# A transformer block with experts: scaled identities, down-weight loads and output statistics are emitted at other places

**Profile.** One profiled execution on the slowest core, in us unless ns is written; L12 is line 12 of the kernel. 1 busy time (PEld: TensorE's weight loads), 2 busy tenths in 40 slices (PEclk: granted clock), 3 DMA queues, 4 the chain that ended last, 5 costly groups with the idle time before them and its releaser, 6 DMA issues.

```text
span 3287.1 us, 31913 instructions; the slowest of 8 cores (3272.4 to 3287.1 us)
## 1 busy us (share of the span) xinstructions
PE 2531.2 (77%) x11570; PEld 1124.9 (34%) x11570; DVE 1218.8 (37%) x2430; ACT 526.8 (16%) x474; POOL 504.3 (15%) x550
## 2 busy tenths in 40 slices
PE   2654554541129999999999999499999999999994
PEld 1221121210114444444444444244444444444442
DVE  5565656555442222222222222522222222222225
ACT  2523425070211001001001001010010010010010
POOL 0000000000002222222222222022222222222220
PEclk9976877775559999999999999699999999999996
DMA  7000000000106876876876877468768768768772
GB/s 162 1 0 0 0 0 0 1 0 2 17 0 65 79 68 66 80 67 67 78 68 65 80 74 67 84 65 77 71 65 77 71 65 77 71 65 78 74 69 66
DMA packets 626057, 179.43 MB, mean 55 GB/s; under 512 B 618608, under 2 KB 619760, under 8 KB 625904
## 3 DMA queue, kind: packets, MB, share of 16 engines
q0 software_dynamic: 621344, 160.55, 51.6%
q1 hardware_dynamic: 4560, 16.84, 1.5%
HBM read 329.48 MB, written 8.39 MB: 103 GB/s over the span
## 4 chain that ended last, share of the span: by engine, by line
PE 69%; DVE 15%; ACT 8%; issue 4%; DMA 3%; DVEq 2%; ACTq 0%; SPq 0%; POOLq 0%
PE py L912 20%; PE pg L847 11%; PE pu L862 11%; PE py L847 9%; PE py L862 9%; ACT tanb L393 6%; DVE uwide L469 3%; DMA wdb<-wd 2%; PE pq L319 2%; PE pq L338 1%; DVEq L62 1%; DVE bnb L153 1%; DVE argb L387 1%; DMA x<-x 1%; PE psc L402 1%
## 5 line engine op out<-in xcount | busy, mean ns | idle before, releaser
L912 PE MATMUL py<-hpr,wdb 128*128 128x512 bf16 x3168 | 718.2, 390 | 50.1 <-DVE hpr L884 40.2
L912 PEld LDWEIGHTS py<-hpr,wdb 128*128 128x128 bf16 x3168 | 314.6, 100 | 447.5 <-issue 98.9
L847 PE MATMUL pg<-xm_fm,wgb 128*128 128x512 bf16 x1728 | 394.2, 381 | 3.0 <-DVE cwb L807 3.0
L862 PE MATMUL pu<-xm_fm,wub 128*128 128x512 bf16 x1728 | 390.6, 379 | 0.0
L833 POOL DMA_DIRECT2D wgb<-wg x176 | 155.3, 882 | 1494.3 <-DVE x L576 811.8
L930 DVE SCALAR_TENSOR_TENSOR yfm<-py,yfm 128x1024 f32<-128x1024 f32 x128 | 156.8, 1225 | 509.1 <-PE py L912 502.1
L876 DVE TENSOR_TENSOR t1b<-sgb,pu 128x1024 bf16<-128x1024 bf16 x108 | 131.9, 1222 | 547.8 <-PE pu L862 547.8
L872 ACT ACTIVATE sgb<-pg 128x1024 bf16<-128x1024 f32 x108 | 110.5, 1023 | 1360.2 <-PE pg L847 1360.2
L847 PE MATMUL py<-xm_fm,wgb 128*128 128x512 bf16 x1440 | 325.5, 379 | 0.0
L862 PE MATMUL py<-xm_fm,wub 128*128 128x512 bf16 x1440 | 325.5, 379 | 0.0
L402 PE MATMUL psc<-tanb,vspb 128*16 128x512 bf16 x512 | 154.6, 431 | 188.6 <-ACT tanb L393 188.5
(11 more groups left out here) (115 smaller groups left out, 1266.1 us busy)
## 6 DMA issues: line engine op xcount, KB each, us to landing
wgb<-wg POOLq DMA_DIRECT2D x176, 256.0 KB, 4.8
wub<-wu POOLq DMA_DIRECT2D x176, 256.0 KB, 4.8
wdb<-wd POOLq DMA_DIRECT2D x128, 352.0 KB, 7.1
x<-x SPq DMA_DIRECT2D x4, 2048.0 KB, 26.8
out<-osc SPq DMA_DIRECT2D x16, 512.0 KB, 2.6
wgb<-wgs POOLq DMA_DIRECT2D x22, 256.0 KB, 4.8
wub<-wus POOLq DMA_DIRECT2D x22, 256.0 KB, 4.7
wdb<-wds POOLq DMA_DIRECT2D x16, 352.0 KB, 6.5
```

The costliest lines, as they stand in the source:

```text
L847: last = e.matmul(gb[:, gg * 512:(gg + 1) * 512], wgb[sl][:, c * 128:(c + 1) * 128], xm_fm[:, c * T + tof + gg * 512: c * T + tof + (gg + ...
L862: last = e.matmul(ub[:, gg * 512:(gg + 1) * 512], wub[sl][:, c * 128:(c + 1) * 128], xm_fm[:, c * T + tof + gg * 512: c * T + tof + (gg + ...
L912: last = e.matmul(pbank[pyn][:, gg * 512:(gg + 1) * 512], wdb[sl][:, ic * 128:(ic + 1) * 128], hpr[:, ic * TH + gg * 512: ic * TH + (gg + ...
```

**Starting point.**

| | before |
|---|---|
| time, median of 3 runs | 3288.86 us (3287.19 to 3408.44) |
| profiled execution, its own time | 3288.66 us |
| its span, slowest core | 3287.1 us |
| TensorE matmul busy | 2531.2 us (77%) |
| VectorE busy | 1218.8 us (37%) |
| ScalarE busy | 526.8 us (16%) |
| GpSimd busy | 504.3 us (15%) |
| mean granted TensorE clock of that core | 0.898 |
| bytes by DMA | 179.43 MB, mean 55 GB/s |
| TensorE waits for `Dsc` (L799) | 73.1 us, 16 times |
| TensorE waits for `hpr` of a routed expert (L912) | 40.2 us, 16 times |
| TensorE waits for down weights (L912) | 5.4 us, 6 times |

**Reference program.**

```python
def ln(x):                      # layer norm without scale and offset
    return (x - mean(x)) / sqrt(var(x) + 1e-5)

x = x + ln(attn(ln(x)))         # windowed additive attention, T=2048, H=1024
h = ln(x)
cw = top2_of_8_router(h)        # weight of each expert for each token, mostly 0
y = 0
for e in range(8):              # wg, wu: [8, 1024, 1408]; wd: [8, 1408, 1024]
    y += cw[:, e] * ((silu(h @ wg[e]) * (h @ wu[e])) @ wd[e])
y += (silu(h @ wg_s) * (h @ wu_s)) @ wd_s      # shared expert
out = x + ln(y)
```

**Modification.** Three things are moved or rewritten. The building of the diagonal matrices is split from the broadcast matmuls and emitted after step `ic = 9` of the expert before, instead of after group `c = 0` of its down projection. The first three loads of the down weights are emitted after steps 8, 9 and 10. In the output tail the statistics of a block stay in a small buffer of two halves (`agg2`, `bnb`), the copies into `stat` are gone, and so are the two operations that made the offset `a4`, which nothing read.

```diff
-            def emit_cwb(eidx, th, bankname):
+            def emit_cwb_d(eidx, th):
...
+                return evd
+
+            def emit_cwb_m(eidx, bankname, evd):
...
+            def emit_cwb(eidx, th, bankname):
+                emit_cwb_m(eidx, bankname, emit_cwb_d(eidx, th))
...
                         ev_t1b_cons = ev_h
                         P.drain("vector")
+                        if ic == IC - 2 and routed and ei + 1 < E:
+                            evd_next[0] = emit_cwb_d(ei + 1, th)
+                        if IC >= 4 and ic >= IC - 3:
+                            cpre = ic - (IC - 3)
+                            if cpre < HC and cpre not in evld_pre:
+                                sl2 = cpre % 3
...
+                                evld_pre[cpre] = P.add(
+                                    "gpsimd", lambda e, sl2=sl2, src_d2=src_d2:
+                                    e.dma_start(
+                                        out=wdb[sl2][:],
+                                        in_=src_d2.rearrange(
+                                            "(ic p) j -> p ic j", p=128)),
+                                    waits=[wdb_free[sl2]] + bar,
+                                    inc=f"dgd{sl2}", inc_amt=16)
...
+                        if c in evld_pre:
+                            evld = evld_pre[c]
+                        else:
+                            evld = P.add("gpsimd", lambda e, sl=sl, src_d=src_d:
...
                         if c == 0 and routed and ei + 1 < E:
-                            emit_cwb(ei + 1, th, "pg")
+                            if evd_next[0] is None:
+                                evd_next[0] = emit_cwb_d(ei + 1, th)
+                            emit_cwb_m(ei + 1, "pg", evd_next[0])
...
-                    P.add("vector", lambda e: e.bn_aggr(agg[:], bnb[:, 0:6 * nst]))
-                    P.drain("vector")
-                    P.add("vector", lambda e, tau=tau: e.tensor_copy(
-                        stat["m4"][:, tau:tau + 1], agg[:, 0:1]))
-                    ev_v4 = P.add("vector", lambda e, tau=tau: e.tensor_copy(
-                        stat["v4"][:, tau:tau + 1], agg[:, 1:2]), inc="v")
-                    P.drain("vector")
-                    ev_a4 = rstd_batch("m4", "v4", "r4", "a4", tau, tau + 1, [ev_v4])
+                    P.add("vector", lambda e, po=po, blk=blk: e.bn_aggr(
+                        agg2[:, po: po + 2],
+                        bnb[:, (blk % 2) * 12: (blk % 2) * 12 + 6 * nst]))
+                    P.drain("vector")
+                    evv = P.add("vector", lambda e, po=po: e.tensor_scalar(
+                        agg2[:, po + 2: po + 3], agg2[:, po + 1: po + 2], EPS,
+                        None, op0=A.add), inc="v")
+                    P.drain("vector")
+                    evq = P.add("scalar", lambda e, po=po: e.activation(
+                        agg2[:, po + 2: po + 3], agg2[:, po + 2: po + 3],
+                        AF.Sqrt), waits=[evv], inc="s")
+                    ev_a4 = P.add("vector", lambda e, po=po: e.reciprocal(
+                        agg2[:, po + 3: po + 4], agg2[:, po + 2: po + 3]),
+                        waits=[evq], inc="v")
+                    P.drain("vector")
```

More of the change, by code:

```diff
@@ L123, in build_program @@
         cw_all = en(nc.sbuf_tensor("cw_all", [128, TT * E], F32))
-        bnb = en(nc.sbuf_tensor("bnb", [128, 6 * max(nst, 2)], F32))
+        bnb = en(nc.sbuf_tensor("bnb", [128, 24], F32))
         agg = en(nc.sbuf_tensor("agg", [128, 2], F32))
+        agg2 = en(nc.sbuf_tensor("agg2", [128, 8], F32))
         smx = en(nc.sbuf_tensor("smx", [128, 32], F32))
@@ L778, in build_program @@
             nload = 0
-            def emit_cwb(eidx, th, bankname):
+            def emit_cwb_d(eidx, th):
                 nonlocal ev_dsc_cons
-                bank = pbank[bankname]
-                ri = eidx % 2
                 evd = None
@@ L793, in emit_cwb @@
                         inc="v" if blk == NTB - 1 else None)
-                evm = None
+                return evd
+            def emit_cwb_m(eidx, bankname, evd):
+                nonlocal ev_dsc_cons
+                bank = pbank[bankname]
+                ri = eidx % 2
                 def cwmm(e, bank=bank):
@@ L822, in build_program @@
                     ev_h = None
+                    evd_next = [None]
+                    evld_pre = {}
                     for ic in range(IC):
@@ L894, in build_program @@
                         P.drain("vector")
+                        if ic == IC - 2 and routed and ei + 1 < E:
[4 more added lines that the diff above has]
+                                sl2 = cpre % 3
+                                if routed:
+                                    src_d2 = d_wd[ei, :, cpre * 128:(cpre + 1) * 128]
+                                else:
+                                    src_d2 = d_wds[:, cpre * 128:(cpre + 1) * 128]
+                                evld_pre[cpre] = P.add(
[6 more added lines that the diff above has]
+                                    inc=f"dgd{sl2}", inc_amt=16)
                     for c in range(HC):
@@ L902, in build_program @@
                             src_d = d_wds[:, c * 128:(c + 1) * 128]
[L903 to L906, removed]
+                        if c in evld_pre:
+                            evld = evld_pre[c]
+                        else:
+                            evld = P.add("gpsimd", lambda e, sl=sl, src_d=src_d:
+                                         e.dma_start(
+                                out=wdb[sl][:],
+                                in_=src_d.rearrange("(ic p) j -> p ic j", p=128)),
+                                waits=[wdb_free[sl]] + bar, inc=f"dgd{sl}",
+                                inc_amt=16)
                         def dmm(e, sl=sl, c=c, pyn=pyn):
@@ L952, in build_program @@
                     free_ev[obk] = ev_yt
+                    po = 4 * (blk % 2)
                     for gi in range((H + 511) // 512):
@@ L955, in build_program @@
                         wdt = min(512, H - s0_)
-                        P.add("vector", lambda e, gi=gi, s0_=s0_, wdt=wdt, ob=ob:
-                              e.bn_stats(
-                            bnb[:, gi * 6:(gi + 1) * 6], ob[:, s0_: s0_ + wdt]),
+                        P.add("vector", lambda e, gi=gi, s0_=s0_, wdt=wdt, ob=ob,
+                              blk=blk: e.bn_stats(
+                            bnb[:, (blk % 2) * 12 + gi * 6:
+                                (blk % 2) * 12 + (gi + 1) * 6],
+                            ob[:, s0_: s0_ + wdt]),
@@ L969, in build_program @@
+                    ev_a4 = P.add("vector", lambda e, po=po: e.reciprocal(
+                        agg2[:, po + 3: po + 4], agg2[:, po + 2: po + 3]),
+                        waits=[evq], inc="v")
+                    P.drain("vector")
                     zi = blk % 2
-                    evz = P.add("vector", lambda e, zi=zi, tau=tau, ob=ob:
+                    evz = P.add("vector", lambda e, zi=zi, po=po, ob=ob:
                                 e.tensor_scalar(
-                        ytv[zi][:], ob[:, 0:H], stat["m4"][:, tau:tau + 1],
-                        stat["r4"][:, tau:tau + 1], op0=A.subtract, op1=A.mult),
+                        ytv[zi][:], ob[:, 0:H], agg2[:, po: po + 1],
+                        agg2[:, po + 3: po + 4], op0=A.subtract, op1=A.mult),
```

**After the run.** The kernel now needs 2.2% less time.

The changed kernel took 3218.95 us in the median of 10 runs, the kernel before 3290.23 us in 10 runs beside it. Both medians hold runs in which the cores of a die were granted a lower clock and took longer; the ratios, times and core spans that follow, here and in the experiments, are of runs or cores without that. The ratio is 0.978, with a 95% interval from 0.9767 to 0.9793: the change saves 2.2%, some 71 us. The profiled execution took 3218.33 us; its cores span 3204.5 to 3216.6 us. The mean span of the eight cores fell from 3281.0 to 3210.1 us, by 70.9 us.

A forecast was written before the change was run, and what follows sets the result against it. TensorE was taken to set the pace, stopping only between phases, with VectorE's chain serial in the output tail. Savings of 67 us in the down-projections and 14 us in the tail, 81 us, gave 3208 us, range 3190 to 3234.

The forecast's parts named there:

- The stop itself: In 14 of 18 down-projections TensorE's 3.08 us wait for the diagonal matrices goes away: 14 x 3.08 = 43 us.
- The clock: In down-projections, clock lost behind the removed stop (0.63 over 4 us) comes back: 1.7 us a phase, 24 us in all.
- The way to no change: In most down-projections the 2.50 us stop alone keeps dropping the clock: 3232 us; within 2%, chance 0.19.
- The output tail: VectorE's serial chain loses two offset steps and a copy: about 0.9 us for each of 16 blocks, 14 us.
- The earlier loads: Down-weight loads issued earlier should bring nothing; crowding the gate weights could cost a few us.

**Why the prediction was nearly right, and where it was off.**

**The main cause.** VectorE built eight small diagonal matrices at a moment when TensorE had nothing else to do, and TensorE stood still for 3.08 us in each of 14 down projections. Built one step earlier, in a pause of VectorE, they cost nothing. This accounts for some 57 of the 71 us: with this part alone in the kernel, cores 4 to 7 ran 57.9 us shorter (a mean of 3280.5 us before, 3222.6 us then), and with the whole change the sum of a core's 18 down projections fell from 764.4 to 707.5 us.

**The stop itself: right.** The forecast multiplied the stop by the number of down projections that have it, 14 x 3.08 = 43 us. TensorE's total wait for the diagonal matrices fell from 73.1 to 28.0 us, which is 43 us for the fourteen and 2 us at the end of the first half, where the shorter output tail lies ahead of the wait. Take as a phase the time from the first matmul of a down projection to the first matmul behind it. At full clock a phase with a broadcast shrank from 41.67 to 38.43 us, by 3.24 us, a little more than the idle time alone; times 14 that is 45 us.

**The clock: right in kind, too large.** The forecast counted 4.8 us a phase, of which 1.7 us was clock given back, 24 us in all. Measured were 4.2 us a phase with a broadcast (43.72 to 39.52 us), of which about 1.0 us was clock and a little load wait. The four phases of a core that have no broadcast even lost 0.5 us each (38.07 to 38.57 us), 2 us in all. So about 11 us came in place of 24 us: 14 x 0.96 - 2 = 11.4, some 9 us of it clock and the rest shorter waits for loads. This is the term that was mis-sized. The forecast priced the stop by the low clock seen behind it, 0.63 over 4 us, and took some off because another stop of 2.50 us, the wait for the last product, lay one group of 22 matmuls earlier and stayed. What it missed is that the two stops share the cost. With only the stop for the diagonal matrices a phase loses 1.71 us, with only the wait for the last product 1.09 us, with both 2.05 us and not 2.80 us. Taking the stop for the diagonal matrices away gives back 2.05 - 1.09 = 0.96 us. The 2.50 us wait that stayed became dearer: the clock fell behind it in 36 of 112 phases (14 on each of eight cores) before the change, and in 63 of 112 after it.

**The way to no change: half of it came.** The forecast named as the strongest way to 3232 us that the 2.50 us wait alone keeps the clock down in most phases. It does so in 63 of 112 phases with a broadcast: after the change most phases take either 38.43 us, at full clock, or 40.12 us. When that wait was taken from the changed kernel as well, by letting the first 20 matmuls start without the last product, the losses were gone, the clock was 1.00 in every phase of the profiled execution, and the time fell to 3153 us, 0.9587 of the kernel before. Between the time at which the next matmul would have been due and its start a stop took about 2.66 us; 18 of them are some 47 us. The phases themselves became 15.5 us shorter in sum. Together that is some 63 us, against 64 us in the mean span.

**The two levels of the clock.** The Trainium skill (TensorE: Matmul & The Clock Gate, section "What's actually happening") states that the clock gate has two levels, 1.2 and 2.4 GHz. The traces agree: in the profiled executions before and after the change the granted clock is either 1.00 or 0.50 at any moment, on all eight cores, and a figure between them, as 0.63 over 4 us, is the mean of a stretch that holds both. At a granted clock of 1.00 the 176 matmuls of a phase without a broadcast take 37.98 us, 215.8 ns each; the same page of the Trainium skill (section "Wait — 56ns, not 53.3ns?") has 215.7 ns for 512 columns at the upper level. In most phases the loss is a whole number of steps of some 1.69 us (38.43 or 40.12 us with a broadcast after the change; 41.67, 43.35 or 45.0 us before).

**The output tail: right.** The forecast had 0.9 us for each of 16 blocks, 14 us. A block of the output tail went from 6.51 to 5.67 us, and the pause between the halves and the tail at the end together gave 13.9 us, 7.1 us of it between the halves, where TensorE waits for VectorE.

**The earlier loads: right.** The forecast gave them nothing, since loads were hardly waited for. With the loads put back to their old place the kernel took 3215.75 and 3216.33 us, as fast as with them moved (3216.84 to 3219.42 us).

In sum, 43 + 24 + 14 = 81 us were forecast and 45 + 11 + 14 = 70 us came, against 70.9 us in the mean span. The forecast of 3208 us was 11 us short of the 3218.95 us measured, mainly by the clock's term.

**What to carry to other kernels.**

Look at short stops of TensorE between phases, and ask which of its operands is made by another engine only after the phase has begun, though its inputs were known long before: emitting it one step earlier, into a pause of that engine, costs nothing. When a stop also lowers the clock, don't price the clock by what is seen behind that stop if another stop lies a few microseconds away: the second may keep about half of the loss, as it did here, and only with both gone did it all come back. A down projection need not wait for its last input to start on the first ones.

**What the runs showed of the hardware.**

A stop of TensorE of 2.50 us, between long stretches of dense matmuls, cost 1.69 us of clock in some phases and nothing in others, with the same work around it. With no other stop in the phase, a stop of 3.08 us cost it in 99 of 112 phases, and in 13 of 14 on each core that did not wait for loads. The 2.50 us stop cost clock in 36 of 112 phases with the 3.08 us stop behind it, and in 63 of 112 without. And the unchanged stop of 2.50 us in phases without a broadcast cost clock in 1 of 32 phases before and in 11 of 32 after (lengths of about 39.7 us beside 37.98 us), though neither they nor the phases' work had changed. The earlier loads are not the reason: with the loads at their old place it was 12 of 32. The time at which the stops came had changed; whether that decides it was not tried.
